# Products of zeros, never read, ahead of eleven groups of TensorE in a gated cross-attention and feed-forward kernel

## The chip, the cores and the metric

One core of one Trainium2 chip. The metric is the device time of one execution in microseconds (us); lower is better. The kernel before takes 1079.19 us (median of 3 runs, 1079.02 to 1079.51).

## The reference

Sixteen sequences of 224 rows of 512 numbers attend to a context of 750 rows of 384 numbers (8 heads of 64), and a quantised feed-forward of 2048 hidden numbers follows. Cut to what matters:

```python
q, k, v = layernorm(x) @ W_q, context @ W_k, context @ W_v          # 8 heads of 64
attn = softmax(where(mask, q k^T / 8, -max))
x = x + tanh(g_xattn) * ((attn @ v) @ W_o + b_o)
h = gelu(bitlinear(layernorm(x), w1, b1))                           # bitlinear: rmsnorm, 8-bit rows,
x = x + tanh(g_ffn) * bitlinear(h, w2, b2)                          # weights of -1, 0 and 1
```

## The kernel before, in words

The order of the work on each engine is written out by hand. `ORDERS` (lines 84 to 186) holds for SP, PE, ACT, DVE and POOL a start, a cycle and an end of items `kind:n:b`; the cycle is repeated for the batches between. Every engine works through its list strictly in that order, and semaphores tie the lists together. b is the batch (0 to 15) and n the piece of it; negative or shifted values in the cycle refer to the batch before.

The kinds on PE are: K, V and Q (projections of context and rows, line 602, each number split in a high and a low float16 half, so three products per contraction tile), S (scores, line 632), PV (sums of the reciprocals, line 647, and the weighted values, line 659), O (output projection, line 602), F1 and F2 (feed-forward, fp8 weights, lines 695 and 706), and WM (two sums over the weights, line 609). On ACT and DVE the same letters name what empties the result: K:0:1 on ACT writes the high half, KL:0:1 on DVE (line 806) the low half; VL is the low half of V (line 800). E and M are softmax steps (lines 961 and 782), H and L the halves of the probabilities (lines 968, 1092, 1097), T a transposing DMA of them (line 558). CX splits the context (ACT line 1012, POOL line 1108). WA, WB, WR and WQ quantise the feed-forward weights in the first 110 us (lines 945, 1081, 952, 769).

Results other than the scores go to a ring of four PSUM banks, `ps_g`. `TURNS` is the list of PE's ring items in PE's order, item number i takes bank i mod 4, and `need_bank` (line 433) makes PE wait until the item four turns earlier has been emptied; `EMPTIED` (line 202) names the semaphore of each kind. Counting in `TURNS`, the item four turns ahead of K:0:1 is V:3:0, which is emptied by VL:3:0 on DVE; DVE's list has `... WQ:3:0 WQ:4:0 WQ:5:0 WQ:6:0 VL:3:0 M:6:0 VL:4:0 M:7:0 ...`. For K:0:0 there is none. For the later ones: F1:0:14 follows PV:0:15; PV:4:15, PV:5:15 and PV:6:15 follow F1:4:14, F1:6:14 and F1:7:14; PV:7:15 follows PV:4:15; O:1:15 follows O:0:15; F1:4:15 follows F1:0:15; F2:0:15 and F2:1:15 follow F1:5:15 and F1:6:15.

`emit` of PE (line 605) waits for the weights of the first group of a kind, then for the bank, then for the group's own inputs:

```python
g = bank(kind, n, b) if kind in EMPTIED else None
if kind in USES_W and b == 0 and n == (1 if kind == "O" else 0):
    pe.wait_ge(wready, USES_W[kind])
if g is not None:
    need_bank(pe, (kind, n, b))
...
elif kind == "K":
    need(pe, "ctx_lo", b, KC - 1)
```

The last rows of the program (the tile of F1:4:15 to F1:7:15 and F2:1:15) have their hidden numbers in other buffers, and their transposes come in two halves, ZT:0 and ZT:1 (line 581); F2:1:15 waits for one half ahead of its first 8 products and for the other ahead of the last 8 (line 705).

Of the kernel before, what the change touches and what calls it, by code (L numbers as in the profile page):

```python
# [9 lines left out]
F16 = mybir.dt.float16  # L10
# [187 lines left out]

RING = 4
EMPTIED = {
    "O": ("x2", 1), "V": ("v_lo", 1), "F1": ("h_lin", NF), "PV": ("attn_raw", 1), "Q": ("q_lo", 1),
# [40 lines left out]
def emptied(kind, n, b):  # L244

    name, times = EMPTIED[kind]
    if kind in TILED:
        return name, tile_of(b, n // times) * times + n % times + 1
    return name, b * PER_BATCH[name] + n + 1
# [7 lines left out]
def build(nc, x_d, ctx_d, mask_d, gx_d, gf_d, wq_d, wk_d, wv_d, wo_d, bo_d, w1_d, b1_d, w2_d, b2_d, out_d):  # L257
    with ExitStack() as stack:
        def sb(name, shape, dt):
            return stack.enter_context(nc.sbuf_tensor(name, shape, dt))  # L260

        def psum(name, shape, dt):
            return stack.enter_context(nc.psum_tensor(name, shape, dt))

        def sem(name):
            return stack.enter_context(nc.semaphore("s_" + name))

        ps_s = psum("ps_s", [128, 2, 2, 512], F32)
        ps_g = [psum(f"ps_g{n}", [128, 512], F32) for n in range(RING)]  # L270

# [64 lines left out]
        h_sb = sb("h_sb", [128, F], F32)  # L336
        hq = sb("hq", [128, F], F16)
        hqt = sb("hqt", [128, KF, ROWS], F16)

        pt_words = pt[:, :, :, :, :].rearrange("p a e t q -> p (a e t q)").bitcast(F32)  # L340
        tail_h = pt_words[:, 0:F]
# [6 lines left out]
        def ffn_buffers(t):  # L348

            if t == NR - 1:  # L350
                return tail_h, tail_hq, tail_hqt, tail_xqt
            return h_sb, hq, hqt[:, :, :], xqt[:, :, :]
# [16 lines left out]
        d_full = [sem(f"d_full{n}") for n in range(2 * NW)]  # L369
        consts = sem("consts")  # L370
        padded = sem("padded")
        whi = sem("whi")
        wready = sem("wready")
        gates = sem("gates")
# [54 lines left out]
        def bank(kind, n, b):  # L429

            return ps_g[TURN[kind, n, b] % RING]

        def need_bank(pe, item):

            turn = TURN[item] - RING
            if turn >= 0:
                name, value = emptied(*TURNS[turn])
                pe.wait_ge(s[name], value)
# [66 lines left out]
        def _(sp):  # L505
            def emit(kind, n, b):
                if kind == "PD":
                    _, staged, dram = SPLITS[n]
                    sp.dma_start(staged, dram[:, :, :]).then_inc(d_w[n], 16)
                    return  # L510
# [50 lines left out]
                elif kind == "XQ":  # L561
                    t = tile_of(b, n)
                    _, _, _, xqt_t = ffn_buffers(t)
                    need_tile(sp, "xq", t)
                    if t == 0:
                        need(sp, "w_mean", 0, 1)
                    if t < NR - 1:
                        need_tile(sp, "hidden", t - 1, NF - 1)
                    sp.dma_start_transpose(xqt_t, xq[:, :]).then_inc(d_xqt[t % 2], 16)
                elif kind == "HT":  # L570
                    t = tile_of(b, n)
                    _, hq_t, hqt_t, _ = ffn_buffers(t)
                    need_tile(sp, "hq", t)
                    if t < NR - 1:
                        need_tile(sp, "ffn_out", t - 1)
                    sp.dma_start_transpose(hqt_t, hq_t[:, :]).then_inc(d_ht[t % 2], 16)
                elif kind == "ZT":

                    sp.wait_ge(z_hq, NF // 2 * (n + 1))
                    part = slice(n * F // 2, (n + 1) * F // 2)  # L580
                    sp.dma_start_transpose(tail_hqt[:, n * KF // 2:(n + 1) * KF // 2, :], tail_hq[:, part])\
                        .then_inc(d_zt[n], 16)
                elif kind == "F2":
                    t = tile_of(b, n)
                    need_tile(sp, "y", t)
                    sp.dma_start(out_d[x_rows(t), :], xr[:, t % HELD, :]).then_inc(d_out[t % HELD], 16)
# [5 lines left out]

        @block.tensor
        def _(pe):
            pe.wait_ge(consts, 5)

            def split_product(out, terms, tiles):
# [7 lines left out]
            def emit(kind, n, b):  # L605
                if kind == "WM":
# [3 lines left out]
                                     stop=True).then_inc(w_total, 1)  # L610
# [2 lines left out]
                    return  # L613
                p = b % 2
                g = bank(kind, n, b) if kind in EMPTIED else None
                if kind in USES_W and b == 0 and n == (1 if kind == "O" else 0):
                    pe.wait_ge(wready, USES_W[kind])
                if g is not None:
                    need_bank(pe, (kind, n, b))
                if kind == "S":  # L620

                    j, half = pair_and_half(b, n)
# [5 lines left out]
                    for c in range(2):  # L628
                        for m, (qa, ka) in enumerate(terms):
                            for e in range(2):  # L630
# [4 lines left out]
                                                      start=(m == 0), stop=(m == len(terms) - 1))  # L635
                    mm.then_inc(s["scores"], 1)
                elif kind == "PV":
# [19 lines left out]
                    for m, (t, va, pa) in enumerate(steps):  # L657
                        for e in range(2):
# [4 lines left out]
                                                  start=(m == 0), stop=(m == len(steps) - 1))  # L663
# [24 lines left out]
                elif kind == "F1":  # L688
                    t, f = tile_of(b, n // NF), n % NF
                    _, _, _, xqt_t = ffn_buffers(t)  # L690
# [3 lines left out]
                    for k in range(KD):  # L694
                        mm = nc.tensor.matmul(g[:, :], xqt_t[:, k, :], w1v[:, k, f * 512:(f + 1) * 512],  # L695
                                              start=(k == 0), stop=(k == KD - 1))
                    mm.then_inc(s["hidden"], 1)
                elif kind == "F2":
# [3 lines left out]
                    _, _, hqt_t, _ = ffn_buffers(t)  # L702
                    for k in range(KF):
                        if t == NR - 1 and k % (KF // 2) == 0:
                            pe.wait_ge(d_zt[k // (KF // 2)], 16)
                        mm = nc.tensor.matmul(g[:, :], hqt_t[:, k, :], w2v[:, k, :],  # L706
                                              start=(k == 0), stop=(k == KF - 1))
                    mm.then_inc(s["ffn_out"], 1)

            for kind, n, b in PE_SEQ:  # L710
                emit(kind, n, b)

        @block.vector
        def _(dve):
            dve.memset(half_neg[:, :], -0.5).then_inc(consts, 1)
            dve.memset(one_up[:, :], 1.0 - MAGIC).then_inc(consts, 1)

# [478 lines left out]
```

## Time and profile before

| | us |
|---|---|
| median of 3 runs | 1079.19 |
| the profiled execution, its own time | 1082.41 |
| its span, first to last instruction | 1080.6 |
| PE busy in the span | 1017.6 (94%) |
| ACT / DVE / POOL busy | 854.5 / 816.6 / 770.4 |

The profile is of one execution. PE is TensorE's matmuls, PEld its weight loads, DVE is VectorE, ACT ScalarE, POOL GpSimd; SPq, ACTq and so on are the sequencers of the engines.
### The profile page before, as it was taken

How to read it: one execution, taken by the hardware profiler on the slowest of the kernel's cores; microseconds unless marked ns; L12 is line 12 of the kernel's file. 1: busy time of each engine (PE TensorE's matmuls, PEld its weight loads, DVE VectorE, ACT ScalarE, POOL GpSimd, SP SyncE). 2: the span in 40 equal slices, each digit the busy share in tenths (PEclk: the TensorE clock that was granted, in tenths of full speed). 3: DMA queues.
4: the chain of work that ended last, by engine and by line, in shares of the span. 5: the costliest groups of instructions: out<-in, count | busy, mean ns of one | idle time of the engine just before them, and what ended most of it. 6: DMA issues, size and time to landing. Idle time of an engine off the chain costs nothing.

```text
span 1080.6 us, 24141 instructions
## 1 busy us (share of the span) xinstructions
PE 1017.6 (94%) x8516; PEld 599.7 (55%) x8516; DVE 816.6 (76%) x1769; ACT 854.5 (79%) x1465; POOL 770.4 (71%) x743
## 2 busy tenths in 40 slices
PE   2958999999999999999999999999999999999686
PEld 1525556555555666555565565656565666556342
DVE  4588768878788678878878768887868777876754
ACT  3899677887969869797968878796987978797834
POOL 5289877677776687778666787867766786877840
PEclk9989999999999999999999999999999999999788
DMA  9488979696878888797787998888678887868734
GB/s 294 165 215 166 187 146 175 134 171 150 167 154 132 170 164 167 150 169 171 141 163 119 167 182 148 163 158 165 140 165 140 166 176 148 166 119 145 142 64 98
DMA packets 480038, 170.79 MB, mean 158 GB/s; under 512 B 458288, under 2 KB 460080, under 8 KB 479536
## 3 DMA queue, kind: packets, MB, share of 16 engines
q1 hardware_dynamic: 479920, 169.25, 78.6%
q8 instruction: 69, 1.13, 0.5%
q14 instruction: 49, 0.40, 0.1%
HBM read 48.09 MB, written 7.34 MB: 51 GB/s over the span
## 4 chain that ended last, share of the span: by engine, by line
PE 81%; ACT 6%; POOL 4%; issue 3%; DVE 3%; DMA 2%; SPq 0%; ACTq 0%; DVEq 0%; POOLq 0%
PE ps_g L602 44%; PE ps_s L632 11%; PE ps_g L706 9%; PE ps_g L659 9%; PE ps_g L695 7%; PE ps_g L647 2%; POOL p L1097 1%; POOL ctx L1108 1%; ACT prob L961 1%; ACT hq L1056 1%; ACT p L968 1%; ACT h_sb L1049 1%; DMA xr<-in_wk 1%; DMA pt<-p 1%; ACT L1049 0%
## 5 line engine op out<-in xcount | busy, mean ns | idle before, releaser
L1097 POOL TENSOR_TENSOR p<-prob,p 112x750 f16<-112x750 f32 x256 | 402.6, 1580 | 118.2 <-ACT p L968 115.4
L782 DVE CUSTOM_DVE_ANT_0 prob<-ps_s,mbias 112x750 f32<-112x750 f32 x256 | 237.0, 936 | 93.3 <-PE ps_s L632 88.8
L602 PE MATMUL ps_g<-ctx,wk 128*128 128x375 f16 x1152 | 203.8, 328 | 34.9 <-POOL ctx L1108 31.2
L961 ACT ACTIVATE prob<-prob,rmin 112x750 f32<-112x750 f32 x256 | 233.0, 913 | 2.0 <-DVE rmin L782 1.6
L602 PE MATMUL ps_g<-wv,ctx 128*128 128x512 f16 (+1 forms) x864 | 199.5, 380 | 0.0
L602 PEld LDWEIGHTS ps_g<-ctx,wk 128*128 128x128 f16 x1152 | 111.2, 99 | 119.5 <-issue 30.0
L632 PE MATMUL ps_s<-k_sb,q_sb 64*112 64x375 f16 x1536 | 150.6, 329 | 7.1 <-DVE rmin L782 6.4
L602 PEld LDWEIGHTS ps_g<-wv,ctx 128*128 128x128 f16 (+1 forms) x864 | 85.1, 103 | 92.6 <-issue 6.3
L968 ACT ACTIVATE p<-prob 112x750 f16<-112x750 f32 x160 | 130.9, 821 | 7.0 <-DMA pt<-p 6.4
L632 PEld LDWEIGHTS ps_s<-k_sb,q_sb 64*112 64x112 f16 x1536 | 89.9, 127 | 63.8 <-issue 39.5
L659 PE MATMUL ps_g<-pt,v_sb 128*64 128x224 f16 (+1 forms) x2448 | 122.8, 255 | 1.5 <-DMA pt<-p 1.5
L659 PEld LDWEIGHTS ps_g<-pt,v_sb 128*64 128x64 f16 x2448 | 110.3, 111 | 1.7 <-issue 1.7
L706 PE MATMUL ps_g<-w,hqt 128*128 128x512 fp8e4 x432 | 100.5, 387 | 7.0 <-DMA hqt<-hq 7.0
L695 PE MATMUL ps_g<-w,xqt 128*128 128x512 fp8e4 x432 | 100.5, 387 | 2.7 <-DMA xqt<-xq 2.7
L1108 POOL TENSOR_TENSOR ctx<-ctx_f,ctx 128x750 f16<-128x750 f32 x47 | 76.9, 1639 | 31.0 <-ACT ctx L1012 30.1
L806 DVE SCALAR_TENSOR_TENSOR k_sb<-ps_g,k_sb 128x375 f16<-128x375 f32 x128 | 66.9, 544 | 36.5 <-ACT k_sb L986 36.5
L986 ACT ACTIVATE k_sb<-ps_g 128x375 f16<-128x375 f32 x128 | 59.0, 477 | 42.3 <-PE ps_g L602 42.2
L881 DVE SCALAR_TENSOR_TENSOR h_sb<-ps_g,sm,b 128x512 f32<-128x512 f32 x108 | 79.7, 748 | 14.5 <-PE ps_g L695 6.3
L800 DVE SCALAR_TENSOR_TENSOR v_sb<-ps_g,v_sb 128x512 f16<-128x512 f32 x96 | 65.2, 683 | 29.7 <-ACT v_sb L1000 29.0
L1092 POOL CAST p<-prob 112x750 f16<-112x750 f32 x96 | 79.7, 831 | 9.3 <-ACT prob L961 8.2
L602 PE MATMUL ps_g<-wo,attn 128*128 128x512 f16 x336 | 79.7, 394 | 3.8 <-POOL attn L1103 3.8
L602 PE MATMUL ps_g<-xt,wq 128*128 128x224 f16 x768 | 82.7, 261 | 0.0
(134 smaller groups left out, 1443.3 us busy)
## 6 DMA issues: line engine op xcount, KB each, us to landing
ctx_f<-in_ctx SPq DMA_DIRECT2D x47, 375.0 KB, 4.0
xa<-in_x SPq DMA_DIRECT2D x16, 448.0 KB, 4.6
xr<-in_x SPq DMA_DIRECT2D x28, 256.0 KB, 3.7
out<-xr SPq DMA_DIRECT2D x28, 256.0 KB, 3.0
pt<-p SPq DMA_TRANSPOSE x256, 4.0
h_sb<-in_w SPq DMA_DIRECT2D x4, 512.0 KB, 5.2
xr<-in_w SPq DMA_DIRECT2D x4, 512.0 KB, 6.0
pt<-in_w SPq DMA_DIRECT2D x3, 512.0 KB, 9.7
```

The lines of the kernel that those rows point to most:

```text
L602: mm = nc.tensor.matmul(out, lhs, rhs, start=(m == 0), stop=(m == len(steps) - 1))
L632: mm = nc.tensor.matmul(ps_s[0:HT, e, c, 0:CH], q_sb[rows, j, qa, half * HT:(half + 1) * HT], k_sb[rows, j, ka, c * CH:(c + 1) * CH], star ...
L659: mm = nc.tensor.matmul(g[e * DH:(e + 1) * DH, 0:queries_of(b)] .rearrange("p (a q) -> p a q", a=len(units)), v_sb[:, p, t, va, (2 * j + e ...
L695: mm = nc.tensor.matmul(g[:, :], xqt_t[:, k, :], w1v[:, k, f * 512:(f + 1) * 512], start=(k == 0), stop=(k == KD - 1))
L706: mm = nc.tensor.matmul(g[:, :], hqt_t[:, k, :], w2v[:, k, :], start=(k == 0), stop=(k == KF - 1))
L782: nc.vector.tensor_tensor_reduce(prob[:, (b * NU + n) % PROBS, :].rearrange("p (c k) -> p c k", c=2), ps_s[0:HT, n % 2, :, 0:CH], mbias[:, ...
L881: nc.vector.scalar_tensor_tensor(out=h_t[:, f * 512:(f + 1) * 512], in0=g[:, :], scalar=sm2[:, t % 2, 4:5], in1=b1[:, f * 512:(f + 1) * 51 ...
L961: nc.scalar.activation(prob[:, (b * NU + n) % PROBS, :], prob[:, (b * NU + n) % PROBS, :], ACT.Exp, bias=rmin[:, n:n + 1], scale=-1.0, acc ...
L968: nc.scalar.activation(p16[:, u % HILO, 0, 0:J], prob[:, (b * NU + n) % PROBS, :], ACT.Copy)\
L1092: nc.gpsimd.tensor_copy(p16[:, u % HILO, 0, 0:J], prob[:, (b * NU + n) % PROBS, :]).then_inc(hi_pool, 1)
L1097: nc.gpsimd.tensor_tensor(p16[:, u % HILO, 1, 0:J], prob[:, (b * NU + n) % PROBS, :], p16[:, u % HILO, 0, 0:J], ALU.subtract).then_inc(s[" ...
L1108: nc.gpsimd.tensor_tensor(ctx[:, 1, n, :], ctx_place(b * KC + n), ctx[:, 0, n, :], ALU.subtract)\
```

## The change

A tile of zeros, 128 by 512 float16, is set by DVE as its first instruction, and PE waits for it ahead of everything else. Before each of eleven groups PE issues a number of matmuls of zeros by zeros (128 by 128 weights, 512 columns) into the bank that the group is about to fill. The group's own first matmul starts the bank anew, so nobody reads them. The wait for the bank is moved ahead of these products and of the wait for the weights; the waits for the group's other inputs stay behind them.

```diff
+UNREAD = {
+    ("K", 0, 0): 45, ("K", 0, 1): 40, ("F1", 0, 14): 8, ("PV", 4, 15): 3, ("PV", 5, 15): 3, ("PV", 6, 15): 3,
+    ("PV", 7, 15): 4, ("O", 1, 15): 6, ("F1", 4, 15): 3, ("F2", 0, 15): 26, ("F2", 1, 15): 3,
+}
...
+        zeros = sb("zeros", [128, 512], F16)
...
+        zeroed = sem("zeroed")
...
         def _(pe):
+            pe.wait_ge(zeroed, 1)
             pe.wait_ge(consts, 5)
...
                 g = bank(kind, n, b) if kind in EMPTIED else None
+                if g is not None:
+                    need_bank(pe, (kind, n, b))
+                for _ in range(UNREAD.get((kind, n, b), 0)):
+                    nc.tensor.matmul(g[:, :], zeros[:, 0:128], zeros[:, :], start=True, stop=True)
                 if kind in USES_W and b == 0 and n == (1 if kind == "O" else 0):
                     pe.wait_ge(wready, USES_W[kind])
-                if g is not None:
-                    need_bank(pe, (kind, n, b))
...
         def _(dve):
+            dve.memset(zeros[:, :], 0.0).then_inc(zeroed, 1)
             dve.memset(half_neg[:, :], -0.5).then_inc(consts, 1)
```

## Rows read from the trace of the kernel before

**Rows 1.** The page, part 1: busy time of TensorE's matmuls in the span.
```profile
PE 1017.6 (94%) x8516; PEld 599.7 (55%) x8516; DVE 816.6 (76%) x1769; ACT 854.5 (79%) x1465; POOL 770.4 (71%) x743
```

**Rows 2.** Timeline, 0 to 40 us: start, length, engine, line, what, count, idle before.
```profile
3.19 0.28 POOL L1073 TENSOR_SCALAR_AFFINE_SELECT ident<-ident 112x112 f16<-112x112 f16 x1
...
5.23 1.28 DVE L819 BATCH_NORM_STATS2 st<-xa 112x6 f32<-112x512 f32 x2 [4.35 <-DMA xa<-in_x]
...
19.55 10.05 PE L602 MATMUL ps_g<-ctx,wk 128*128 128x375 f16 x45 [19.55 <-POOL ctx L1108]
...
24.84 0.15 PEld L602 LDWEIGHTS ps_g<-ctx,wk 128*128 128x128 f16 x1 [0.17 <-issue]
25.14 4.09 PEld L602 LDWEIGHTS ps_g<-ctx,wk 128*128 128x128 f16 x26 [0.16 <-issue]
```

**Rows 3.** The chain that ended last, 19 to 34 us: start, length, what.
```profile
30.13 1.38 ACT wv L935
...
31.53 1.76 DVE wv L739
```

**Rows 4.** Timeline of PE alone, 56 to 82 us.
```profile
56.36 1.32 PE L602 MATMUL ps_g<-xt,wq 128*128 128x224 f16 x12
69.29 4.79 PE L602 MATMUL ps_g<-ctx,wk 128*128 128x375 f16 x18 [11.61 <-POOL ctx L1108]
74.01 1.17 PE L632 MATMUL ps_s<-k_sb,q_sb 64*112 64x375 f16 x12
```

**Rows 5.** Timeline of DVE alone, 66 to 70 us.
```profile
66.09 1.69 DVE L769 TENSOR_SCALAR w<-hq 128x1024 fp8e4<-128x1024 bf16 x1 [0.23 <-ACT hq L952]
67.70 0.68 DVE L800 SCALAR_TENSOR_TENSOR v_sb<-ps_g,v_sb 128x512 f16<-128x512 f32 x1
```

**Rows 6.** Stretches: their us, busy us by engine, then granted clock, DMA share, GB/s.
```profile
62.50:63.00 0.50, 0.00 (x0) 0.00 (x0) 0.18 (x1) 0.50 (x2) 0.50 (x2) 0.67 0.97 369
72.75:73.00 0.25, 0.25 (x3) 0.13 (x2) 0.25 (x1) 0.25 (x3) 0.00 (x0) 0.69 1.29 289
103.50:104.00 0.50, 0.50 (x4) 0.25 (x2) 0.50 (x4) 0.50 (x3) 0.50 (x1) 0.63 0.48 97
```

**Rows 7.** Timeline of ACT alone, 72 to 75 us.
```profile
73.57 1.03 ACT L986 ACTIVATE k_sb<-ps_g 128x375 f16<-128x375 f32 x2
```

**Rows 8.** One stretch of 30 us: busy PE, PEld, DVE, ACT, POOL, clock, DMA share, GB/s.
```profile
69.50:99.50 30.00, 29.91 (x249) 17.65 (x247) 26.98 (x51) 28.93 (x57) 26.19 (x21) 0.94 0.90 200
```

**Rows 9.** Timeline of PE alone, 27 to 135 us.
```profile
102.72 2.17 PE L602 MATMUL ps_g<-ctx,wk 128*128 128x375 f16 x9 [3.16 <-DVE q_sb L811]
```

**Rows 10.** Timeline of PE alone, 940 us to the end.
```profile
1003.88 3.61 PE L695 MATMUL ps_g<-w,xqt 128*128 128x512 fp8e4 x16 [0.20 <-DMA xqt<-xq]
...
1022.85 6.46 PE L695 MATMUL ps_g<-w,xqt 128*128 128x512 fp8e4 x16 [2.52 <-DMA xqt<-xq]
...
1040.56 5.28 PE L602 MATMUL ps_g<-wo,attn 128*128 128x512 f16 x12 [1.67 <-POOL attn L1103]
1045.63 3.66 PE L706 MATMUL ps_g<-w,hqt 128*128 128x512 fp8e4 x16
...
1053.37 3.63 PE L695 MATMUL ps_g<-w,q_sb 128*128 128x512 fp8e4 x16 [0.63 <-DVE h_sb L881]
...
1067.65 6.25 PE L706 MATMUL ps_g<-w,hqt 128*128 128x512 fp8e4 x16 [6.85 <-DMA hqt<-hq]
1073.73 3.62 PE L706 MATMUL ps_g<-w,ctx 128*128 128x512 fp8e4 x16
```

**Rows 11.** The chain that ended last, 1029 to 1042 us.
```profile
1030.49 1.37 SPq L558
...
1031.96 5.72 DMA pt<-p
```

**Rows 12.** Timeline of SP's queue, from 1066 us: two halves of the last transpose (line 581).
```profile
1069.00 2.62 SPq L581 DMA_TRANSPOSE ctx<-k_sb  x2
```

**Rows 13.** DMA issues, 1068 to 1072 us: count, median us from issue to landing.
```profile
ctx<-k_sb SPq DMA_TRANSPOSE x2, 3.2
```

## The prediction, made before the change was timed

> **What bounds the kernel now.** I read the page's busy times first: TensorE is busy for 94% of the span [rows 1], so the middle of the program is its own work, and little else can be won than its pauses and what a pause does to its clock. Then I read PE's timeline at both ends for pauses, the stretches for the granted clock around them, DVE's and ACT's timelines for what is queued there, and the chain for what sets the end.
>
> At the start PE first works at 19.55 us, when POOL has split the context, and it works slowly: 18 weight loads lie between 19.55 and 25.14, one every 0.31 us, while the 26 after that take 4.09 us, 0.157 each [rows 2]. That is 375 columns at 1.2 GHz and then at 2.4 GHz. The chain runs from these products through ACT's split of wv to DVE's [rows 3], so this loss is on the path.
>
> The second pause is 11.61 us long, up to K:0:1 at 69.29 [rows 4]. In it the granted clock falls, at about 62.8, and comes back at about 72.9 [rows 6]: the 18 products of K:0:1 and K:1:1 take 4.72 us to the next start (74.01), where 18 at 0.157 would be 2.83, so 1.9 us are lost. From 69.5 to 99.5 PE is then busy for 29.91 of 30 us [rows 8]: there is nothing in which it could make up for a late start.
>
> At the end F1:4:14, O:1:15 and F2:0:15 come after pauses of 2.52, 1.67 and 6.85 us and run at the low clock [rows 10]. O:1:15 takes 5.07 us to the next start for 12 products, 0.42 each; 16 products at the high clock take 3.62, drain included, so I use 0.22.
>
> **The bank of K:0:1.** This is the step that I weigh most. The 40 products ahead of K:0:1 stand behind the wait for its bank, which VL:3:0 on DVE gives free. That is the row at 67.70, right behind WQ:6 at 66.09: it ends at 68.38 [rows 5]. So of the 11.61 us of pause only 69.29 - 68.38 = 0.9 us lie behind the wait. The rest of the pause cannot be filled from here, and K:0:1 stands behind all 40 on PE.
>
> The products begin at 68.4, at the low clock. In the rows the clock comes back 3.6 us after PE resumes at 69.29, and 5.6 us after it begins at 19.55 [rows 2, 4, 6]; I take the moment that the rows show, 72.9, 4.5 us on. That is 4.5 / 0.42 = 10.7 products, and 29.3 x 0.22 = 6.4 us for the others: they end at 79.3 (78.9 to 79.9 by the two bounds). K:0:1 and K:1:1 then need 2.8 and S:4:0 starts at 82.2 in place of 74.01: **8.2 us late**, the saved 1.9 included.
>
> Who waits: ACT's K:0:1 at 73.57 [rows 7], and in ACT's list behind it all of WA:10 to WA:15, whose sums set the start of the second half of the weights' quantisation on POOL, ACT and DVE. ACT is busy for 28.93 and PE for 29.91 of those 30 us [rows 8], so ACT can give back about 1 us and PE nothing. The next pause, 3.16 us ahead of K:7:1, ends with DVE's low half of Q:0:1 [rows 9], behind that quantisation; it moves along. I carry 8.2 through, low bound 6 (ACT gives 1 back, DVE another 1), high bound 8.8. What is late next is K:7:1's bank, then the middle of the program, which is PE's own work.
>
> The Trainium skill (TensorE: Matmul & The Clock Gate, Part 2, step 1) says that matmuls stay in program order and that only weight loads are pulled ahead. By it K:0:1 cannot overtake the 40; no run here shows two such groups that could change places. By the opposite the term would be nothing.
>
> **The 45 products ahead of K:0:0** need no bank. They start when the constants are done, 3.47 [rows 2], plus what the new memset on DVE puts ahead of them; I take 3.9. The memset itself is hidden: DVE's next work is at 5.23 after 4.35 us of idleness [rows 2]. With the same 4.5 us to the high clock they need 4.5 + 34.3 x 0.22 = 12 us and end near 16 (15.4 to 16.7). Then 3.6 us of pause are left before 19.55. After a pause of 3.16 us, ahead of 102.72, the clock did fall, 0.9 us into the new work, and the 9 products took 2.17 [rows 6, 9]. So the gain lies between nothing (falls in the pause, K:0:0 as slow as before) and 5.59 - 18 x 0.157 = 2.8 us (stays high). The nearest row is that pause, and there the price was half of the 3.4 us that the clock stayed low (about 1.7): I take 2.8 - 1.7 = **1.1 us** gained, carried through ACT's and DVE's split of wv [rows 3].
>
> **The end.** F1:0:14 has only 0.20 us of pause [rows 10], so its 8 products (1.8 us) delay it by 1.5. Behind it are S:5:15 and DVE's M:10. What ends the wait at 1022.85 is the transpose of xq, which SP issues behind T:10 of the probabilities, POOL's work, and POOL does not wait for these; I cost it at nothing, 1.5 if that cover is gone.
>
> PV:4:15 has no pause ahead of it: 3 x 0.22 = 0.66 late. SP waits for it before it issues the last transposes, at 1030.49, and the last lands 5.72 after 1031.96 [rows 11], so PV:7:15 and O:1:15 are 0.66 later as well; the products at PV:5 to PV:7 fit into the waits for that transpose. With them and the 6 ahead of O:1:15, PE has no long pause any more, and O:1:15 should take 12 x 0.22 = 2.6 instead of 5.07: 2.4 - 0.66 = 1.8 gained. The 3 ahead of F1:4:15 come behind the bank for which it waits already (0.63 of pause [rows 10]), so they cost 0.66, of which I let 0.3 reach the path, since GE:0:15 on ACT runs beside it. F2:0:15 then starts 1.5 earlier, at 1066.15. Its 26 products (5.7 us) fit into the 6.85 and leave 1.15: the clock stays, and F2:0:15 takes 16 x 0.22 = 3.5 instead of the 6.08 to 1073.73. It ends at 1069.7, the 3 products at 1070.3.
>
> But F2:1:15 needs the first half of the last transpose, issued at 1069.00 and landing 3.2 later [rows 12, 13], at 1072.2; 1.5 earlier, that is 1070.7. That is the new wait. It starts there instead of at 1073.73: **3.0 us** gained. Bounds: 1.0, if O:1:15 stays slow and only the 1.5 up to the transpose is left, less the delays; 4.5, if the clock's fall at F1:4:14 shifts in my favour too.
>
> **Sum.** 8.2 - 1.1 - 3.0 = +4.1 us. Against the profiled execution's 1082.41 that is 1086.5; its own time stands 3.2 above the median of the runs, and I put the difference on the median: 1079.19 + 4.1 = **1083.3 us**. The extremes of the terms give 6 - 2.8 - 4.5 = -1.3 and 8.8 - 0 - 1.0 = +7.8.
>
> **Rivals.**
> *The late K:0:1 is made up for.* If what ends the pauses ahead of 102.72 and 124 us is not held up with PE, those 3.16 and 2.14 us take in 5.3 of the 8.2 and the change gives +2.9 - 4.1 = -1.2: 1078.0, no difference. Against it stands ACT's list with K:0:1 ahead of WA:10, and the 28.93 of 30 us.
> *The bank comes early, faster.* If VL:3:0 were done 9 us ahead of the context, by 60.5, the 40 products would be hidden, the 1.9 us won instead: -1.9 - 1.1 - 3.0 = -6, 1073.2. This decides where DVE passes WQ:6 earlier; against it DVE waits there for ACT, which waits for POOL, and no part of the change is in that chain before K:0:0.
> *Products of zeros do not hold the clock.* Then the change doesn't do what it says: 45 x 0.42 = 19 us end at 23, 3.5 late; 40 x 0.42 = 17 us make K:0:1 16 late, and it is still slow; the end loses some 2. That is +21.5, 1100.7. The traces show no product of zeros. The Trainium skill (the same page, Part 4) says that transposes through TensorE are not counted as busy for the clock as other matmuls are, so by it there is work on this engine that occupies it without raising its clock; these here are plain matmuls.
>
> **How the numbers follow.** My forecast gets 0.78, the made-up delay 0.10, the early bank 0.06, the zeros without effect 0.06. About 0.2%, 2.2 us, is what a measurement of this kernel can tell from no change. Slower is 0.78 less 0.07 for its own low end (early gains near their bounds), plus 0.06: 0.77. Same takes 0.06 of that and 0.07 of the made-up delay: 0.13. Faster is the early bank, 0.03 of the made-up delay with K:0:0 at its best, and 0.01: 0.10. The range, 1077.5 to 1086.5, takes in the made-up delay and most of the terms' bounds, and leaves out the early bank, the zeros without effect and the last of the high end. My forecast alone would be 1080 to 1086.5.
>
> **What would show it.** In the changed profile: a block of 40 matmuls that starts after DVE's VL:3:0 and not where PE falls idle near 57.7; K:0:1 about 10 us after the context is ready, at full clock; ACT idle ahead of its K:0:1; O:1:15 and F2:0:15 with distances of 0.22 a product; F2:1:15 waiting for the transpose of line 581. Wrong: the block in the middle of the pause, or K:0:0 at 0.157 from its start on with the whole 2.8 us, or blocks that stay at 0.42 to their end.

## The result and the profile after

| us | before | after |
|---|---|---|
| median of 7 runs each | 1079.29 (1079.02 to 1080.70) | 1082.92 (1081.53 to 1083.32) |
| ratio, 95% interval | 1 | 1.003 (1.0018 to 1.0042) |
| the profiled execution, its own time | 1082.41 | 1082.21 |
| its span | 1080.6 | 1080.4 |

The change costs 3.6 us (1.9 to 4.5), 4.1 were forecast. The two profiled executions show no difference: the one of before stands 3 us above its median, the one of after 0.7 below. So spans are not compared here; stretches between the same two pieces of work are.

PE's timeline of the changed kernel, from its start and around K:0:1 (start, length, engine, line, what, count, idle before). L629 is the products of zeros, L610 the line that was 602, L644 the scores, L617 the sums over the weights (in the experiments with a shorter `UNREAD` these lines are one less):

```profile
3.72 11.99 PE L629 MATMUL ps_g<-zeros 128*128 128x512 f16 x45 [3.72 <-POOL ident L1086]
18.85 8.72 PE L610 MATMUL ps_g<-ctx,wk 128*128 128x375 f16 x45 [3.14 <-POOL ctx L1121]
...
31.61 1.17 PE L644 MATMUL ps_s<-k_sb,q_sb 64*112 64x375 f16 x12 [0.59 <-DVE q_sb L824]
...
47.06 0.38 PE L617 MATMUL ps_g<-wsum,xqt 128*128 128x1 f32 x2 [1.22 <-DVE wsum L768]
...
66.38 10.32 PE L629 MATMUL ps_g<-zeros 128*128 128x512 f16 x40 [10.73 <-DVE v_sb L813]
76.54 3.04 PE L610 MATMUL ps_g<-ctx,wk 128*128 128x375 f16 x18
79.51 1.17 PE L644 MATMUL ps_s<-k_sb,q_sb 64*112 64x375 f16 x12
...
90.78 0.38 PE L617 MATMUL ps_g<-wsum,xqt 128*128 128x1 f32 x2
```

The pause ahead of K:0:1 is still there, 10.73 us beside 11.61 [rows 4], and DVE's write of the low half of V ends it, not the context. Only then come the 40 products, and K:0:1 behind them. DVE's timeline has that write, and ACT's the cast of K:0:1 that waits:

```profile
65.65 0.68 DVE L813 SCALAR_TENSOR_TENSOR v_sb<-ps_g,v_sb 128x512 f16<-128x512 f32 x1
```
```profile
78.18 0.48 ACT L999 ACTIVATE k_sb<-ps_g 128x375 f16<-128x375 f32 x1 [6.55 <-PE ps_g L610]
```

The chain of the changed kernel from 60 to 90 us (start, length, what) now runs through the bank and the zeros. At this place the unread products are the path:

```profile
62.88 1.14 ACT hq L965
64.02 0.02 issue
64.05 0.07 DVE w L782
64.11 1.54 issue
65.65 0.69 DVE v_sb L813
66.34 0.05 issue
66.38 10.32 PE ps_g L629 x40
76.71 2.87 PE ps_g L610 x18
79.58 1.10 PE ps_s L644 x12
```

Stretches of the changed kernel (us, busy PE, PEld, DVE, ACT, POOL, granted clock, DMA share, GB/s):

```profile
18.00:18.50 0.50, 0.00 (x0) 0.00 (x0) 0.50 (x3) 0.00 (x0) 0.50 (x1) 0.79 1.50 295
21.50:22.00 0.50, 0.50 (x5) 0.25 (x3) 0.00 (x0) 0.14 (x1) 0.00 (x0) 0.80 1.03 385
69.00:69.50 0.50, 0.50 (x3) 0.22 (x2) 0.50 (x1) 0.50 (x3) 0.50 (x1) 0.51 1.01 300
69.50:70.00 0.50, 0.50 (x4) 0.20 (x2) 0.50 (x3) 0.50 (x3) 0.50 (x1) 1.00 1.24 229
75.00:105.00 30.00, 29.90 (x257) 17.91 (x255) 20.94 (x38) 24.92 (x48) 20.86 (x17) 1.00 0.76 148
```

At 69.5 us the clock goes from 1.2 to 2.4 GHz while PE has done nothing but products of zeros for 3.1 us. At the start the clock is high when the 45 products end, falls near 18.3 us, inside the pause that they leave, and is back near 21.7. The last row answers to [rows 8]: PE is full again, ACT has fallen to 24.92.

PE's timeline at the end (L707 and L718 are the feed-forward) answers to [rows 10]:

```profile
1043.99 2.76 PE L610 MATMUL ps_g<-wo,attn 128*128 128x512 f16 x12 [0.48 <-POOL attn L1116]
1046.60 3.62 PE L718 MATMUL ps_g<-w,hqt 128*128 128x512 fp8e4 x16
...
1061.85 5.78 PE L629 MATMUL ps_g<-zeros 128*128 128x512 f16 x26
1068.82 3.63 PE L718 MATMUL ps_g<-w,hqt 128*128 128x512 fp8e4 x16 [1.19 <-DMA hqt<-hq]
1072.28 0.81 PE L629 MATMUL ps_g<-zeros 128*128 128x512 f16 x3
1073.51 3.63 PE L718 MATMUL ps_g<-w,ctx 128*128 128x512 fp8e4 x16 [0.41 <-DMA ctx<-k_sb]
```

O:1:15 takes 2.61 us to the next start in place of 5.07, F2:0:15 runs at the high clock, and F2:1:15 has the new wait for the transpose.

### The profile page after: what moved, and what is told of

Same layout as the page of the kernel before. It is cut to its first block, busy times and chain, and to the rows that moved or that the text cites. A ratio compares the mean times of both kernels' runs of the same rounds, so it can differ in the third digit from the quotient of the medians.

```text
span 1080.4 us, 24421 instructions
## 1 busy us (share of the span) xinstructions
PE 1042.4 (96%) x8660; PEld 611.8 (57%) x8660; DVE 817.7 (76%) x1770; ACT 854.5 (79%) x1465; POOL 769.3 (71%) x743
## 3 DMA queue, kind: packets, MB, share of 16 engines
HBM read 48.09 MB, written 7.34 MB: 51 GB/s over the span
## 4 chain that ended last, share of the span: by engine, by line
PE 84%; ACT 6%; issue 3%; DVE 3%; POOL 2%; DMA 1%; ACTq 0%; POOLq 0%; SPq 0%; DVEq 0%
PE ps_g L610 45%; PE ps_s L644 11%; PE ps_g L671 9%; PE ps_g L718 8%; PE ps_g L707 7%; PE ps_g L659 2%; PE ps_g L629 1%; ACT prob L974 1%; POOL ctx L1121 1%; ACT p L981 1%; ACT hq L1069 1%; ACT h_sb L1062 1%; DMA xr<-in_wk 1%; ACT L1062 0%; ACT hq L1056 0%
## 5 line engine op out<-in xcount | busy, mean ns | idle before, releaser
L610 PE MATMUL ps_g<-ctx,wk 128*128 128x375 f16 x1152 | 201.5, 326 | 6.9 <-DVE q_sb L824 3.2
L610 PE MATMUL ps_g<-wv,ctx 128*128 128x512 f16 (+1 forms) x864 | 199.5, 380 | 0.0
L610 PEld LDWEIGHTS ps_g<-ctx,wk 128*128 128x128 f16 x1152 | 110.6, 98 | 90.4 <-issue 11.7
L644 PE MATMUL ps_s<-k_sb,q_sb 64*112 64x375 f16 x1536 | 150.5, 329 | 7.3 <-DVE rmin L795 6.7
L610 PEld LDWEIGHTS ps_g<-wv,ctx 128*128 128x128 f16 (+1 forms) x864 | 85.1, 103 | 92.6 <-issue 6.3
L644 PEld LDWEIGHTS ps_s<-k_sb,q_sb 64*112 64x112 f16 x1536 | 89.9, 127 | 63.8 <-issue 39.9
L718 PE MATMUL ps_g<-w,hqt 128*128 128x512 fp8e4 x432 | 97.8, 379 | 1.2 <-DMA hqt<-hq 1.2
L707 PE MATMUL ps_g<-w,xqt 128*128 128x512 fp8e4 x432 | 97.9, 380 | 0.0
L610 PE MATMUL ps_g<-xt,wq 128*128 128x224 f16 x768 | 82.7, 261 | 0.0
L1013 ACT ACTIVATE v_sb<-ps_g 128x512 f16<-128x512 f32 x96 | 56.0, 586 | 30.4 <-PE ps_g L610 30.2
```

Source lines behind the costliest of these rows:

```text
L610: mm = nc.tensor.matmul(out, lhs, rhs, start=(m == 0), stop=(m == len(steps) - 1))
L644: mm = nc.tensor.matmul(ps_s[0:HT, e, c, 0:CH], q_sb[rows, j, qa, half * HT:(half + 1) * HT], k_sb[rows, j, ka, c * CH:(c + 1) * CH], star ...
```

## The experiments

Each kernel was timed beside the kernel before on the same chip; ratios are to that, with 95% intervals. Four stretches are read from PE's timeline of one execution each, as distances of starts: **start** is K:0:0 to the first scores, **middle** the first to the second pair of sums over the weights (it holds K:0:1), **late** O:1:14 to O:0:15 (it holds F1:0:14 and F1:4:14, and products of zeros in the change, a0, e1 and e4 alone), **end** O:0:15 to the end of the last product.

| kernel | ratio | us to before | start | middle | late | end |
|---|---|---|---|---|---|---|
| before, profiled first | | | 14.10 | 36.34 | 30.55 | 47.00 |
| before again (b0) | 0.9996 (0.9982 to 1.0011) | -0.4 | 13.15 | 36.36 | 30.44 | 46.48 |
| the change | 1.003 (1.0018 to 1.0042) | +3.6 | 12.76 | 43.72 | 27.32 | 43.48 |
| the change again (a0) | 1.002 (1.0006 to 1.0033) | +2.2 | 13.93 | 44.31 | 27.88 | 43.43 |
| e1: without K:0:1's | 0.997 (0.9955 to 0.9985) | -3.2 | 13.01 | 37.25 | 27.22 | 43.49 |
| e2: K:0:1's 40 alone | 1.0033 (1.0017 to 1.005) | +3.6 | 14.09 | 44.40 | 26.10 | 45.64 |
| e3: K:0:0's 45 alone | 0.9972 (0.9959 to 0.9984) | -3.0 | 13.05 | 36.37 | 26.10 | 45.69 |
| e4: the nine at the end alone | 0.9961 (0.9949 to 0.9974) | -4.2 | 13.65 | 36.37 | 28.59 | 43.44 |
| e5: 57, 40 with the bank early, four at the end | 0.9933 (0.991 to 0.9957) | -7.2 | 11.38 | 37.88 | 26.13 | 43.26 |
| e6: 40 alone, bank early | 0.9982 (0.9966 to 0.9999) | -1.9 | 13.61 | 36.36 | 26.11 | 46.46 |
| e7: 57, four at the end | 0.9932 (0.9912 to 0.9952) | -7.3 | 11.37 | 36.33 | 26.11 | 42.49 |
| e8: 57 at K:0:0 alone | 0.9966 (0.9952 to 0.9981) | -3.7 | 11.38 | 36.90 | 28.04 | 44.03 |
| e9: four at the end alone | 0.9966 (0.9954 to 0.9977) | -3.7 | 13.66 | 36.34 | 28.04 | 42.90 |
| e10: 20 at K:0:1 alone | 1.0029 (1.0016 to 1.0041) | +3.1 | 13.66 | 39.85 | 26.41 | 43.46 |

### The parts one by one

The change without the 40 products at K:0:1 (e1):

```diff
-    ("K", 0, 0): 45, ("K", 0, 1): 40, ("F1", 0, 14): 8, ...
+    ("K", 0, 0): 45, ("F1", 0, 14): 8, ...
```

> The change without the 40 products ahead of K:0:1; the other ten groups keep theirs. Theory (the 40 stand behind the bank's release and cost some 7.5 us, 5.4 to 8.2): 1082.9 - 7.5 = 1075.4 us, that is 3.9 below the kernel before (ratio 0.9964). Rival (the late K:0:1 is mostly made up for, and the loss is elsewhere, at the blocks of the end that have no pause): the 40 cost 3 us at most and this stays at 1080 or above. In the profile: K:0:1 starts at the low clock again, about 2 us before 69.3.

Measured 0.997. Taking one entry away turns a loss of 3.6 (repeated: 2.2) into a gain of 3.2, so in the company of the other parts the 40 products cost 6.8 (5.4), as forecast (7.5, 5.4 to 8.2).

They alone (e2):

```diff
-UNREAD = { ... }
+UNREAD = {("K", 0, 1): 40}
```

> The 40 products ahead of K:0:1 alone. Theory: 1079.3 + 7.5 = 1086.8 us (ratio 1.0070); S:4:0 some 7.5 us later than in the kernel before, K:7:1's pause of 3.16 us unchanged and moved along. Rival (made up for): 1082 or less, with the pauses ahead of 102.72 and 124.25 us shorter by what is missing.

Measured 1.0033, +3.6 us (1.8 to 5.4). PE's timeline shows the same picture as in the change; K:0:1 starts at 78.73 there:

```profile
67.91 10.99 PE L628 MATMUL ps_g<-zeros 128*128 128x512 f16 x40 [10.76 <-DVE v_sb L812]
```

The middle is 44.40 - 36.35 = 8.05 us longer, but the time only 3.6, half of what was expected. In the profile the delay is not made up for behind K:0:1; it is the late stretch that is 4.4 us shorter, 26.10 us beside 30.55 and 30.44, though this kernel has no products there (below, under what stays open).

The 45 products ahead of K:0:0 alone (e3), and the nine groups of the end alone (e4):

```diff
+UNREAD = {("K", 0, 0): 45}
```

> The 45 products ahead of K:0:0 alone. Theory (the clock falls in the 3 us left over, somewhat into or ahead of the group): 1.1 to 1.4 us faster, 1078.0 (ratio 0.9988). Rival 1 (clock stays high): 2.8 faster, 1076.5. Rival 2 (nothing reaches the end): 1079.3.

```diff
+UNREAD = {
+    ("F1", 0, 14): 8, ("PV", 4, 15): 3, ("PV", 5, 15): 3, ("PV", 6, 15): 3,
+    ("PV", 7, 15): 4, ("O", 1, 15): 6, ("F1", 4, 15): 3, ("F2", 0, 15): 26, ("F2", 1, 15): 3,
+}
```

> The nine groups of the last part alone, 59 products. Theory: 3.0 us faster by O:1:15 and F2:0:15 at the high clock, 1076.3 (ratio 0.9972). Rival (the profiled pair of kernels shows 6.8 us gained from O:1:14 to the end, of which 2.7 by F1:4:14's clock and 1.3 by an earlier transpose, if those belong to the change and not to the run): 1072.5. Rival 2 (the blocks that have no pause give it back): 1078 to 1079.

Measured 0.9972 and 0.9961. Both gain. The time of e3 is that of its first rival, a clock that stays high, but its start is not: 13.05 us, 11.38 with 57 products. The end of e4 is 43.44 us long, as in the change.

### The same kernels again

> The kernel before once more, for a second profile of it. Ratio 1.000. Theory (the profile of before that the prediction read caught F1:4:14 at the low clock by the moment at which the clock fell in that execution, not by the kernel): here the stretch from O:1:14 to the end takes about 72 us instead of 77.55, as it did in the two experiments without products there (71.7, 71.8). Rival (the kernel before always runs F1:4:14 at the low clock): 75 or more.

> The change once more. Theory: from WM:0 to WM:1 43.7 to 44.4 us again where the kernel before takes 36.3, so +7.4 to 8; -1.0 at K:0:0; about -1 from O:1:14 to the end; that is +5.4, ratio 1.005. Rival (the first comparison's ratio holds): 1.003.

The kernel before against itself gave 0.9996, and the change 1.002, inside the first interval and nearer to its rival (1.003) than to what was expected (1.005). The second profile of before corrects one reading: I had come to take the low clock of F1:4:14 [rows 10] for an accident of the first profile, but here too the clock is low in a part of it, 5.30 us beside 3.61 at the high one, and the rival holds:

```profile
1022.25 5.30 PE L695 MATMUL ps_g<-w,xqt 128*128 128x512 fp8e4 x16 [2.43 <-DMA xqt<-xq]
```

### The bank

e6 has the 40 products alone, and DVE empties V:3:0 five items earlier, behind PW:3:0. e5 has that too, with the 45 products ahead of K:0:0 raised to 57 and the end cut to the four groups that stand in front of a pause, with 28 in place of 26 ahead of F2:0:15:

```diff
-    KL:7:0 WQ:0:0 WQ:1:0 PW:3:0 WQ:2:0 WQ:3:0 WQ:4:0 WQ:5:0 WQ:6:0 VL:3:0 M:6:0 ...
+    KL:7:0 WQ:0:0 WQ:1:0 PW:3:0 VL:3:0 WQ:2:0 WQ:3:0 WQ:4:0 WQ:5:0 WQ:6:0 M:6:0 ...
...
+UNREAD = {("K", 0, 1): 40}
```

> The 40 products ahead of K:0:1 alone, with VL:3:0 moved on DVE to behind PW:3:0. Theory (it was the bank's release that made the 40 dear): the block starts near 58.5 instead of 67.9, hides in the pause, K:0:1 runs at 0.157 a product; WM:0 to WM:1 takes 34.5 to 35 us (36.3 in the kernel before, 44.4 with the 40 behind the late bank); 1.5 to 1.9 faster than before, ratio 0.9984. Rival (the 40 cost time wherever they stand): as e2, 1.003.

and for e5, beside the same line of DVE's list:

```diff
+UNREAD = {("K", 0, 0): 57, ("K", 0, 1): 40, ("PV", 7, 15): 4,
+          ("O", 1, 15): 6, ("F2", 0, 15): 28, ("F2", 1, 15): 3}
```

> VL:3:0 moved on DVE from behind WQ:6:0 to behind PW:3:0, so that the bank of K:0:1 is free near 59 us; 57 products ahead of K:0:0 instead of 45; 28 instead of 26 ahead of F2:0:15; none ahead of F1:0:14, PV:4 to PV:6 and F1:4:15 of the last part. Theory: K:0:0 gains 2 to 2.8, K:0:1 1.9, the end 2.5 to 3.5: 6.5 to 8 below the kernel before, ratio 0.993. Rival (the clock falls all the same, as single pauses decide): 3 below, ratio 0.997.

In e6 the products lie where they were meant to, in the pause:

```profile
57.80 8.81 PE L628 MATMUL ps_g<-zeros 128*128 128x512 f16 x40 [1.17 <-DVE v_sb L812]
68.17 3.05 PE L609 MATMUL ps_g<-ctx,wk 128*128 128x375 f16 x18 [1.56 <-POOL ctx L1120]
71.15 1.17 PE L643 MATMUL ps_s<-k_sb,q_sb 64*112 64x375 f16 x12
72.25 4.06 PE L609 MATMUL ps_g<-wv,ctx 128*128 128x512 f16 x18
78.23 1.17 PE L643 MATMUL ps_s<-k_sb,q_sb 64*112 64x375 f16 x12 [1.93 <-DVE rmin L794]
```

The 8 us are gone: the middle is 36.36, and the ratio goes from 1.0033 (e2) to 0.9982 with the same 40 products. So 40 products cost only where the bank comes late. The early VL:3:0 without any product was not run, so what this move alone does to the time is not known. K:0:1 and K:1:1 run at the high clock, 2.98 us to the next start beside 4.72, and what they save comes back as a wait of 1.93 for DVE's minimum three rows further on. In the kernel before, DVE's minimum and PE reach these scores together (DVE's timeline, then PE's):

```profile
79.13 0.07 DVE L782 DVE_READ_ACCUMULATOR2_ANT rmin<- 112x1 f32 x1
```
```profile
79.26 1.17 PE L632 MATMUL ps_s<-k_sb,q_sb 64*112 64x375 f16 x12
```

From K:0:1 to these scores it is 9.97 us there, 10.06 in e6 and 9.97 to 10.00 in the six other executions without a late block in which the two groups took 2.98 to 4.79 us. So at this place a faster clock gains nothing; a slower one costs: the two groups took 5.72 us in e1 and 5.44 in e8, and the distance is 10.86 and 10.52. The ratio of e6, 0.9982, is what was expected, but not its middle (34.5 to 35 expected), so the profile does not show the 1.9 us to come from K:0:1. e5 measured 0.9933, 7.2 us faster than before; its middle is 1.5 us longer, since in that execution the clock fell in a block of V, whose 18 products from 76.75 us on took 5.75 us in place of 4.06.

### How many products, and without K:0:1

e10 halves the block at K:0:1, e8 has 57 products ahead of K:0:0 alone, e9 four groups of the end alone, e7 is e8 and e9 together, DVE's list as before:

```diff
+UNREAD = {("K", 0, 1): 20}
```

> 20 products instead of 40 ahead of K:0:1, alone. Theory (each one behind the late bank costs its own length): the last 20 at the high clock fall away, 4.4 us: WM:0 to WM:1 39.8 us (36.35 with none, 44.2 with 40), 3.4 slower than the kernel before, ratio 1.003. Rival (the delay is absorbed up to some length): 37.5 or less.

```diff
+UNREAD = {("K", 0, 0): 57}
```

> 57 products ahead of K:0:0 alone. Theory (the 45 leave a pause of 3 to 3.9 us in which the clock falls in most executions, the 57 leave next to none): from K:0:0 to S:0:0 11.4 us where the kernel before takes 13.2 to 14.1, 2.2 faster, ratio 0.998; in the profile no fall of the clock between 4 and 30 us. Rival (the clock's fall comes later and takes it back): 0.9995.

```diff
+UNREAD = {("PV", 7, 15): 4, ("O", 1, 15): 6, ("F2", 0, 15): 28, ("F2", 1, 15): 3}
```

> The four groups of the end alone, without F1:0:14, PV:4 to PV:6 and F1:4:15. Theory (those five only delay what follows, by 0.57 to 0.66 each where they show, and give nothing): from O:1:14 to the end 69.5 to 70.5 where the nine take 70.7 to 72.0 and the kernel before 71.7 to 77.5; 3.5 faster than before, ratio 0.9967. Rival (the five keep the clock high up to O:1:15 and are needed): 71.5 or more and O:1:15 slow.

```diff
+UNREAD = {("K", 0, 0): 57, ("PV", 7, 15): 4, ("O", 1, 15): 6, ("F2", 0, 15): 28, ("F2", 1, 15): 3}
```

> 57 products ahead of K:0:0 and the four groups of the end (PV:7:15, O:1:15, F2:0:15, F2:1:15), nothing ahead of K:0:1 and VL:3:0 where it was. Theory (what K:0:1 gains at the high clock is not on the path: S:5 then waits for DVE): as e5_best, ratio 0.9935, K:0:1 slow and S:5 without a pause of 1.9 us. Rival (it is on the path): 1.9 us slower than e5_best, ratio 0.995.

e10 shows the delay in the middle growing with the block: 20 products put 39.85 - 36.35 = 3.5 us there, 40 put 7.4 to 8.05. The times do not show it: 1.0029 with 20 and 1.0033 with 40, each with an interval of some 0.15% to either side.

```profile
67.58 6.46 PE L628 MATMUL ps_g<-zeros 128*128 128x512 f16 x20 [10.73 <-DVE v_sb L812]
73.88 3.04 PE L609 MATMUL ps_g<-ctx,wk 128*128 128x375 f16 x18
```

e7 (0.9932) is as fast as e5 (0.9933), which agrees with the middle of e6: nothing is seen to be had at K:0:1 with an early bank. By itself this is weak, for the intervals are some 0.2% wide to either side, as much as the 1.9 us in question. Its -7.3 is the sum of e8's -3.7 and e9's -3.7. Its start and end on PE:

```profile
3.72 14.31 PE L628 MATMUL ps_g<-zeros 128*128 128x512 f16 x57 [3.72 <-POOL ident L1085]
18.93 7.34 PE L609 MATMUL ps_g<-ctx,wk 128*128 128x375 f16 x45 [0.89 <-POOL ctx L1120]
...
127.87 4.64 PE L609 MATMUL ps_g<-xt,wq 128*128 128x224 f16 x24 [3.12 <-DMA xt<-xh]
...
1036.93 2.76 PE L609 MATMUL ps_g<-wo,attn 128*128 128x512 f16 x12 [0.63 <-POOL attn L1115]
...
1061.42 3.63 PE L717 MATMUL ps_g<-w,hqt 128*128 128x512 fp8e4 x16 [1.06 <-DMA hqt<-hq]
...
1066.12 3.63 PE L717 MATMUL ps_g<-w,ctx 128*128 128x512 fp8e4 x16 [0.42 <-DMA ctx<-k_sb]
```

The 57 leave 0.89 us of pause, and K:0:0's 45 products take 7.34 us beside 8.72 behind the 45 products and 10.05 before [rows 2]. e7 and e5 beat both kernels; e7 does it with fewer products and the lists untouched. e8 and e9 were expected at 0.998 and 0.9967.

## Why the prediction was right, step by step

**The bank of K:0:1: right, and it decides the sign.** The block starts in the row behind the write of V's low half and not where PE falls idle. I had 8.2 us carried through; the middle shows 43.72 - 36.34 = 7.4 and 44.31 - 36.34 = 8.0, with 20 products 3.5, with the bank early none. The first scores behind K:0:1, S:4:0, came 7.5 us later in the change, 8.1 in its repeat and 8.2 in e2, all counted from the first sums over the weights. What I gave as the reason that nothing makes up for it, PE full behind K:0:1, is the stretch from 75 to 105 us above; the later pause ahead of K:7:1 stayed 3.16 us long (108.06 in the changed kernel, 102.72 before) and the one after it 2.13 us (2.14 before). These are the two pauses of the rival of the made-up delay: it did not come about. That 8.2 is high for the change's own profile is the clock: it came back 3.1 us after the block began, where I took 4.5.

**The price of the early-bank rival: not borne out.** I put it at -1.9 for K:0:1 at the high clock. Its condition was made true in e6. The time did fall by 1.9 (0.1 to 3.7), but the middle did not get shorter, so as far as the profile shows the number is met by luck. I had taken the rows at 69.29 and 74.01 [rows 4] for a loss on the path without looking at what holds the scores behind them, DVE's minimum. Behind the late block it is another matter: there PE reaches these scores 8.06 us after K:0:1 starts and does not wait for DVE, so the clock saved at K:0:1 (2.97 us in place of 4.72) does count, as the 8.2 has it.

**K:0:0: the mechanism right, its size not fixed.** I took a gain of 1.1, between 0 and 2.8. The start is 13.70 us long in the mean of the seven kernels without products there (13.15 to 14.10), 13.19 in the four with 45 (12.76 to 13.93): 0.5. As the step said, the pause that is left lets the clock fall. In the repeat of the change it fell near 17.3 us and was back near 24.1, and nothing was gained. With 57 products the start is 11.38, which is 2.7 less than in the execution from which I worked and 2.3 less than the mean: the upper end of the term.

**The end: right.** I took 3.0, between 1.0 and 4.5. With the nine groups the end is nearly the same in every execution, 43.43 to 43.49 in four of them. Without any it varies from 43.46 to 47.00, with a mean of 45.5 over seven: the gain is 3.5 against the execution from which I worked, 2.1 against the mean. That one was the longest of the seven, which I could not see from a single profile. O:1:15 at 2.61, F2:0:15 at the high clock and the wait of F2:1:15 came as forecast. Delays are there too: with four groups alone the end is 42.49 to 43.26, 0.6 shorter in the mean (42.88) than with nine. I had 0.3 for F1:4:15; the 0.66 of PV:4:15 falls ahead of this stretch. F1:0:14's 8, costed at nothing, were not tried by themselves, but they do not show on the path: from O:1:14 to F1:4:14 the change takes 21.76 us and its repeat 21.75, the kernels without them 21.45 to 23.38.

**Products of zeros without effect: fallen**, by the rise at 69.5 us inside the block and by the 7.34 us of K:0:0.

**The sum** was nearer than its parts deserve, and that is luck. The measured stretches of the change, +7.4, -0.5 and -2.1, make +4.8, for a measured 3.6 and 2.2. Measured against these means each of the three terms was too large, and they differ in sign. And the late stretch got 3.2 us shorter (2.7 in the repeat), which the sum does not have; only the bound of 4.5 at the end allowed for F1:4:14.

**What stays open.** Of the kernels with few parts, some are faster than their first stretches say: e2 by 4 us (8.05 longer in the middle, +3.6 in time), e3 by 2, e6 by 2. The sum of e2, e3 and e4 is -3.6 where the change measures +3.6. The column "late" shows where this lies. It is 30.55 and 30.44 us in the two executions of before and 26.10 to 28.59 in all twelve of the other kernels, eight of which have no products there. In it F1:4:14 waits for the transpose of its rows, 2.52 and 2.43 us in before and at most 1.45 in the twelve, and it takes 6.46 and 5.30 us in before and 3.61 in nine of the twelve. In e3, whose only products stand a millisecond earlier:

```profile
1021.96 3.61 PE L706 MATMUL ps_g<-w,xqt 128*128 128x512 fp8e4 x16 [1.30 <-DMA xqt<-xq]
```

So products in this stretch are not what shortens it. It may be something that all changed kernels share: the tile of zeros, the wait for it, or the earlier wait for the bank. That was not tried by itself; a kernel with the tile of zeros and no products would tell. Two executions of before are few, and they are late in different ways: in one the transpose is issued 1.4 us later than in e3, counted from O:1:14, in the other it is on its way for 5.12 us beside 2.75. If the share is common, e3, e4, e8 and e9 each hold it in their gain, and the times of the parts do not simply add up; that e7 is the sum of e8 and e9 speaks against it. The rest of the program differs between executions too: in e7 a pause of 3.12 us for the transpose of the rows stands ahead of 127.87, followed by 4.64 us at the low clock where the kernel before takes 2.46, and the kernel is still the fastest. So the price of a part in time is known to no better than some 3 us.

## What to carry to other kernels

Filler must be looked at as an instruction with a wait of its own: not where the engine falls idle, but where the filler's own buffer comes free, decides whether it lies in the pause or behind it. Fill a pause up to just short of the arrival of the input (ahead of K:0:0, up to 0.9 us left kept the clock in three kernels, 2.9 to 3.9 us lost it in three others), and only ahead of groups that nothing else holds up; the clock saved elsewhere turns into the next wait. Where one profile's span says "no difference", compare stretches, over the whole program and not only where the change is, and take the times from many runs.

## What the hardware showed that I had not expected

The end of the program varies by 3.5 us between executions of kernels that are the same there (43.46 to 47.00), while with the nine groups it stands still within 0.06 (with four, within 0.8). Most of it is the clock of O:1:15, and the length of its pause does not decide that: behind 1.67 us it takes 5.07 us to the next start in the kernel before [rows 10], behind 2.22 it takes 2.59 in e10, which has no products there:

```profile
1042.95 2.75 PE L609 MATMUL ps_g<-wo,attn 128*128 128x512 f16 x12 [2.22 <-POOL attn L1115]
```

The products of zeros removed an uncertainty as much as a loss. And the late start of K:0:1 let ACT fall to 24.92 us busy of 30, without any of it coming back on PE.
